# Another order of the latent attention: one projection, one square, one root and seven fp6 instructions moved

### Which function is being tuned?

```python
q = latents @ Wq                               # latents: layer norm of x
kv = concatenate([layer_norm(ctx), latents], axis=1) @ Wkv
k, v = split(kv, 2, axis=-1)                   # then 8 heads of 64
q = l2norm(q) * q_scale
k = l2norm(k) * k_scale
sim = einsum('bhid,bhjd->bhij', q, k) * 8.0    # context columns masked
attn = softmax(sim)
out = layer_norm(einsum('bhij,bhjd->bhid', attn, v) @ Wo)
x = x + out
# fp6 layer, blocks of 32 columns:
scales = maximum(max(abs(blocks)) / 7.5, eps)
xq = nearest_on_grid(blocks / scales)          # e2m3 grid
x = x + (xq * scales) @ wd.T + bias
```

### What does the change do?

TensorE projects the context keys (second row block of lcT, into M[0]) right behind the own keys and ahead of the first transposed maxima. ScalarE copies and squares them ahead of the first exponentials, and takes the root ahead of the second ones. VectorE runs parts 0 and 1 of fp6 (seven instructions) ahead of the first quotient, and parts 2 and 3 (six) where all thirteen stood.

```diff
--- before.py
+++ after.py
@@ -739,14 +739,14 @@
                         fq_turn(c)
                     if nxt:
                         put(M[1][:, :], lcT[n % 2][:, 0, :], lwkv[:, 0:INNER]).then_inc(s_("l_qk"), 1)
+                        pe_until.wait_ge("l_sq", 3 * n + 1)
+                        put(M[0][:, :], lcT[n % 2][:, 1, :], lwkv[:, 0:INNER]).then_inc(s_("l_qk"), 1)
                     if on:
                         l_max(c, 0)
                         l_scoresT(c, 0)
                         l_scores(c, 1)
                         l_shift(c, 0)
                     if nxt:
-                        pe_until.wait_ge("l_sq", 3 * n + 1)
-                        put(M[0][:, :], lcT[n % 2][:, 1, :], lwkv[:, 0:INNER]).then_inc(s_("l_qk"), 1)
                         pe_until.wait_ge("l_sq", 3 * n + 2)
                         put(M[1][:, :], lcT[n % 2][:, 0, :], lwkv[:, INNER:]).then_inc(s_("l_v"), 1)
                     if c == B - 1:
@@ -1061,17 +1061,18 @@
                         l_raw(n, 1, 1)
                     if on:
                         l_max(c, 0)
-                        l_exps(c, 0)
                     if nxt:
                         l_raw(n, 2, 0)
                     if on:
+                        l_exps(c, 0)
                         l_max(c, 1)
                     if nxt:
                         l_vals(n, 1, 1)
+                    if nxt:
+                        l_rsqrt(n)
                     if on:
                         l_exps(c, 1)
                     if nxt:
-                        l_rsqrt(n)
                         l_vals(n, 0, 0)
                         l_turned(n, 0, 1)
                         l_turned(n, 1, 2)
@@ -1687,13 +1688,14 @@
                         dve_until.wait_ge("l_grs", c)
                         normed(gn[:, :], x_res[:, b, :], mom[:, b, 0:1], rs[:, b, 1:2]).then_inc(s_("l_gn"), 1)
                         dve_until.wait_ge("l_gn", c)
+                        dve_until.wait_ge("l_ft", c - 1)
+                        fp6(fq[:, :], gn[:, :], "l_fq", (0, 1))
                     if on:
                         l_quotient(c, 0)
                     if c == B - 1:
                         l_quotient(c, 1)
                     if prev:
-                        dve_until.wait_ge("l_ft", c - 1)
-                        fp6(fq[:, :], gn[:, :], "l_fq")
+                        fp6(fq[:, :], gn[:, :], "l_fq", (2, 3))
                     if on and c < B - 1:
                         l_quotient(c, 1)
 
```

### What does the profiler show before the change?

The page is one execution under the profiler, slowest core; times in us unless marked ns, Lnnn a source line. Parts: engine busy times, 40 slices in busy tenths (PEclk is TensorE's granted clock), DMA queues, the critical chain, the costliest instruction groups (busy, mean ns, idle before and its releaser), DMA issues.

```text
span 762.9 us, 21787 instructions
## 1 busy us (share of the span) xinstructions
PE 688.1 (90%) x8604; PEld 456.5 (60%) x8604; DVE 593.7 (78%) x1456; ACT 416.5 (55%) x884; POOL 315.4 (41%) x513
## 2 busy tenths in 40 slices
PE   4899999988999984579999999999999999999995
PEld 4356655556666663236666646766666666666673
DVE  7868999986999995888997754577777777777765
ACT  2476656433444441537787776666656656566630
POOL 5256656663544542323655203433333333333231
PEclk9999999999999997679999999999999999999998
DMA  8200000000000000000000000000000000000000
GB/s 262 76 2 3 2 3 3 2 2 2 3 2 2 3 2 1 1 1 3 3 3 3 3 2 2 1 4 5 6 4 5 4 4 5 6 4 5 5 8 8
DMA packets 8648, 8.86 MB, mean 12 GB/s; under 512 B 1186, under 2 KB 7266, under 8 KB 8420
## 3 DMA queue, kind: packets, MB, share of 16 engines
q1 hardware_dynamic: 8548, 7.47, 3.2%
HBM read 6.42 MB, written 1.05 MB: 10 GB/s over the span
## 4 chain that ended last, share of the span: by engine, by line
PE 64%; DVE 27%; issue 5%; ACT 2%; POOL 1%; DMA 0%; SPq 0%; ACTq 0%; POOLq 0%; DVEq 0%
PE M L279 18%; PE sA L279 17%; PE OB L279 15%; PE sB L279 8%; DVE mx L1475 5%; DVE big L1445 4%; PE M L647 3%; DVE rden L1409 2%; DVE xn_all L1317 2%; DVE mm_hl L1482 2%; DVE fitr L1463 2%; PE M L724 1%; DVE big L1547 1%; DVE hmax L1550 1%; DVE mm_hl L1483 1%
## 5 line engine op out<-in xcount | busy, mean ns | idle before, releaser
L884 ACT ACTIVATE probs<-sB 128x1024 f32<-128x1024 f32 x64 | 65.8, 1028 | 44.7 <-PE sB L279 43.8
L1475 DVE TENSOR_REDUCE mx<-sA 128x8 f32<-128x1024 f32 x64 | 78.1, 1220 | 14.5 <-PE sA L279 13.6
L1107 POOL TENSOR_SCALAR rs<-mom 128x1 f32<-128x1 f32 (+1 forms) x100 | 19.6, 196 | 155.9 <-DVE mom L1314 150.3
L1242 POOL TENSOR_TENSOR big<-big,lr 128x512 f32<-128x512 f32 x48 | 48.7, 1044 | 66.7 <-ACT lr L1006 66.7
L279 PE MATMUL sA<-zz,qk 32*128 32x512 f32 x256 | 73.3, 643 | 0.1
L279 PE MATMUL sB<-zz,qk 32*128 32x512 f32 x256 | 73.3, 645 | 0.0
L279 PE MATMUL M<-lwkv,xcT 128*128 128x512 f32 x128 | 65.8, 614 | 0.0
L1111 POOL TENSOR_TENSOR rs<-rs,halves 128x1 f32<-128x1 f32 (+1 forms) x100 | 58.2, 582 | 8.3
L279 PE MATMUL OB<-probs,vz 128*32 128x128 f32 x1536 | 54.4, 284 | 4.0 <-DVE oT L1413 2.4
L866 ACT ACTIVATE probs<-big 128x1024 f32<-128x1024 f32 x32 | 33.7, 1054 | 34.8 <-DVE big L1445 34.8
L279 PE MATMUL OB<-probs,izero 128*32 128x128 f32 x1536 | 51.9, 276 | 0.0
(11 more groups left out here) (291 smaller groups left out, 1839.6 us busy)
## 6 DMA issues: line engine op xcount, KB each, us to landing
x_res<-x_dram SPq DMA_DIRECT2D x4, 256.0 KB, 4.0
wide_sb<-wide_in_dram SPq DMA_DIRECT2D x1, 1024.0 KB, 5.9
out_dram<-x_res SPq DMA_DIRECT2D x16, 64.0 KB, 1.5
lwkv<-l_wkv_dram SPq DMA_DIRECT2D x1, 512.0 KB
sqx_sb<-sq_x_dram SPq DMA_DIRECT2D x1, 384.0 KB, 6.5
rope_sb<-rope_in_dram SPq DMA_DIRECT2D x1, 320.0 KB, 8.7
sqd_sb<-sq_d_dram SPq DMA_DIRECT2D x1, 256.0 KB
lwq<-l_wq_dram SPq DMA_DIRECT2D x1, 256.0 KB
```

The costliest lines, as they stand in the source:

```text
L884: a(half_of(probs_of(ph, c), u), sB[:, :].rearrange("p (h t) -> p h t", t=T), ACT.Exp, scale=SCALE)\
L1242: p.tensor_tensor(qkn[n % 2][:, k, :].rearrange("p (h e) -> p h e", e=LD), qkr[n % 2][:, k, :].rearrange("p (h e) -> p h e", e=LD), spanne ...
L1475: v.tensor_reduce(mx[hf][:, :], sA[:, :].rearrange("p (h t) -> p h t", t=T), AX.X, ALU.max)\
```

### How long did it take before?

| | before |
|---|---|
| median of 3 runs | 766.67 us (764.99 to 771.86) |
| profiled execution, its span | 764.66 us, 762.9 us |
| PE busy in the span | 688.1 us (90%) |
| DVE busy | 593.7 us (78%) |
| ACT busy | 416.5 us (55%) |
| POOL busy | 315.4 us (41%) |
| PE busy in 640 to 680 us | 38.29 of 40 us |
| DVE busy in 640 to 680 us | 31.06 of 40 us |
| granted clock in 640 to 680 us | 1.00 |
| fq transpose, wait for its copy in 560 to 730 us | 3.7 us, 9 times |

### What was expected?

TensorE was taken to bound the latent stage's 17.9 us steps; 2.2 to 2.6 us more a step over 14 steps gave 31 to 36 us, trimmed for slack and overlap to 797 us, range 782 to 805.

### Did it help?

Change in run time: +5.6%.

The changed kernel takes 808.46 us (805.43 to 811.07), the kernel before 766.22 us (764.99 to 771.86), four runs each. The ratio is 1.0555, with a 95% interval of 1.0525 to 1.0585: slower by 42 us. The forecast of 797 us (782 to 805) had the direction and the held-up quotient right; the time lies 3.5 us above its range.

What follows compares the result with a forecast made beforehand.

Steps and rivals of the forecast that it cites:

- held-up quotient: Latent stage: the first quotient, behind seven fp6 instructions, frees OB later; the second half's product starts 1.5 to 1.9 us later.
- Some overlap of the neighbouring waits should take a little off: 797: Latent stage: overlapping neighbouring waits, with slack in the last steps, bring the 31 to 36 us loss down to 797 us.
- the forecast's own sum of 31 to 36 us: Latent stage: 2.2 to 2.6 us more a step, over 14 steps, makes 31 to 36 us.
- The sum of a step: A latent step: product 1.5 to 1.9 us later, plus 0.86 for the projection, less 0.2: 2.2 to 2.6 us.
- the rest of the cycle: Latent step outside second scores to second product: the projection now ahead of the scores adds 0.86 us, 0.2 comes back.
- small gaps: TensorE, latent step: fq's transpose avoids its 0.1 us gap and the sooner root ends a small wait; 0.2 us back.
- The way to the other side: Latent stage: sooner gn lets the seven fit VectorE's idle 0.76 and 0.90 us; 764 us (within 1%: chance 0.06).
- an fq transpose that waits no longer: TensorE, latent step, other-side case: only the fq transpose is what TensorE waits for; some 0.2 us a step given back.

### Why was the prediction wrong in its size?

**The main cause of the outcome** is the place of the seven fp6 instructions. TensorE's second half product needs the OB columns that VectorE's first quotient empties, and the quotient now stands behind seven instructions. TensorE waits 2.1 us for it in every regular step, and a step takes 20.47 us instead of 17.91. With the seven alone moved in the old kernel, it took 815.87 against 765.61 us; with everything moved but the seven, 769.19 us. This step of the forecast was right.

**The step that failed, and put the time out of the range,** is TensorE's clock: the forecast turned its new waits into time at full clock and had no term for what the waits do to it. Fourteen steps of 2.56 us more are 35.8 us, which on the kernel before gives 802 us, inside 782 to 805. But in the profiled execution the granted clock fell from 1.00 to 0.50 after each of the first two such waits of the stage, and two steps took 23.74 and 23.35 us instead of 20.47, together 6.2 us. With ten unread matmuls in each wait the clock stayed at 1.00 there, no step was long, and the kernel took 802.71 instead of 808.46 us. That a long wait can lower the clock is in the Trainium skill, "TensorE: Matmul & The Clock Gate", section "HAM oscillation — how this bites in real kernels", which tells of a kernel whose TensorE waits in each pass and begins each pass at half clock. The trace agrees in kind and not in number: a wait of 2.1 to 2.3 us came in all fourteen steps, and the clock fell in two of them; with the seven alone moved, where the wait was 2.7 to 2.9 us, four of fourteen steps were long. Why it fell in some steps and not in others stays open, and how often it falls in executions that were not profiled can't be read.

**"Some overlap of the neighbouring waits should take a little off: 797"** failed too, and made the central figure too low. The steps cost 35.8 us, at the upper end of the forecast's own sum of 31 to 36 us (798 to 803 us in all), and nothing was taken off. The 797 lay below the whole of that sum without a row behind it.

**The sum of a step** was forecast at 2.2 to 2.6 us and measured at 2.56, partly by luck, as three errors in it largely offset each other. Counted from the start of the second half's scores, the second product was to start after 9.5 to 9.9 us and started after 10.02 (before: 7.98). Two terms of that were off. The normalised row on which the fp6 instructions work came 3.89 us after the start of the maxima, where 4.1 to 4.5 were forecast: 0.2 to 0.6 us gained. The seven were taken at 3.04 us, their length in the old trace, and took 3.78: 0.74 us lost. This price was the mis-sized term. In the old place the first of GpSimd's three scalings was over before the seven began; in the new place all three run beside them. With the scalings cut to an eighth of their columns, the seven took 2.09 us and the step fell by the same 1.69 us. The third is the rest of the cycle, forecast at +0.66 (0.86 for the projection that is now ahead of the scores, less 0.2 for small gaps) and measured at +0.52: the new order closes a little more than was thought. With the seven put back behind the quotient, a step is 0.22 us longer than before, which is what is left of a new wait of TensorE of 0.47 us for the later row maxima.

The rest of the difference between the two profiled spans, 3.4 us ahead of the stage, lies in code that the change does not touch; its cause is not shown, but the clock was lower there (0.94 in the first 40 us, before 1.00), and the start of the stage varies by 2.2 us between the profiled executions of four other kernels with the same code ahead of it. The times of the change by the median, 42 us, match 35.8 for the steps and 6.2 for the clock; the exact match is partly luck, since the time differs between executions (spans of 803.7 to 809.3 us).

**The way to the other side**, in which the seven fit into VectorE's idle 0.76 and 0.90 us, did not come about. They need 2.09 us even with almost no work of GpSimd beside them, and then the kernel still took 779.11 us. The gain that it counted on, an fq transpose that waits no longer, is there and is 0.18 us a step: it starts 1.07 us after the first half's scores, before 1.25.

### What carries over to other kernels?

When work moves ahead of an instruction that frees a buffer, look up who waits for that buffer and how much slack it has; here it was 0.45 us behind the quotient and 0.9 us of idle time just ahead of it, against 3.78 us of inserted work. Idle time further away did not count by itself. Price moved instructions by what will run beside them in the new place, and not by their old rows alone. Once TensorE gets a new wait of some microseconds, put steps at half clock into the upper bound of the range, and don't trim a sum of rows by a guess.

### What did the runs show of the hardware?

- GpSimd's scalings held VectorE up by whole instructions. A 128x4 tensor_scalar took 0.17 us with little beside it and 0.58, 0.81 or 1.01 us beside a scaling of GpSimd; the AND of 128x128 int32 values took 0.23 against 0.95 us; the product with the block scale 0.29 us where no scaling ran beside it and 0.88 beside one. In the changed kernel three such instructions end within about 0.1 us of the end of a GpSimd scaling, while a reduction (0.28 us) and a reciprocal (0.18 us) between them kept their length. GpSimd lost almost nothing: a scaling of all eight heads took 1.04 to 1.09 us in every kernel, and the three together 3.09 us against 3.05. The Trainium skill, "SBUF — State Buffer", section "SBUF: two separate sides", calls the port pair that GpSimd shares with VectorE, for VectorE's instructions with two inputs in SBUF or in a two-port mode, an "exclusive lock", which whoever starts first holds for the whole instruction. The ends of the instructions agree with that; which of them ran in a two-port mode no run here shows.
- A wait of 2.3 us on TensorE, and the next of 2.1 us, in a stage that is busy otherwise, were followed by some ten and some three microseconds at 0.50 of the clock, the level of 1.2 GHz; twelve more waits of 2.1 us in the same trace were not, and none was in the kernel with 1.8 us of unread matmuls in each wait.
